# Norms between the stages of a four-stage transformer kernel: where Pool's copies, the bias, the statistics' banks and the idle products stand

**Profiler page.** How to read it: one execution, slowest core, us unless ns; L and a number is a source line. 1 busy time by engine, 2 the same in 40 slices (tenths; PEclk the granted TensorE clock), 3 DMA queues, 4 the chain that set the end, 5 groups by cost and what they waited for, 6 DMA issues and landing times.

```text
span 344.8 us, 6027 instructions; the slowest of 8 cores (342.6 to 344.8 us)
## 1 busy us (share of the span) xinstructions
PE 291.1 (84%) x2229; PEld 160.3 (46%) x2229; DVE 231.2 (67%) x624; ACT 177.9 (52%) x357; POOL 97.3 (28%) x101
## 2 busy tenths in 40 slices
PE   0598979998999999999999988778778776877872
PEld 0484436553444444444443343335567543556642
DVE  3832672267788988988891027979872697887263
ACT  1363032203317977887796712356676356667610
POOL 2532209317000000000000002566552056655210
PEclk9999999999999999999999999899999999999998
DMA  7998000000242000000000000011100001110001
GB/s 137 276 310 311 23 1 2 1 1 0 55 102 75 0 3 0 2 2 0 3 2 0 2 0 1 0 32 30 32 19 2 0 0 30 33 32 17 1 0 31
DMA packets 7085, 13.53 MB, mean 39 GB/s; under 512 B 1952, under 2 KB 3104, under 8 KB 6928
## 3 DMA queue, kind: packets, MB, share of 16 engines
q1 hardware_dynamic: 6624, 12.58, 13.1%
q10 hardware_dynamic: 432, 0.57, 0.7%
HBM read 9.08 MB, written 0.26 MB: 27 GB/s over the span
## 4 chain that ended last, share of the span: by engine, by line
PE 51%; DVE 18%; issue 11%; ACT 7%; DVEq 6%; POOL 4%; POOLq 2%; DMA 1%; ACTq 0%
PE ps L1462 11%; PE ps L1424 8%; PE ps L1285 7%; PE ps L1450 5%; PE ps L1369 3%; ACT l_p L785 3%; PE ps L1382 2%; PE ps L1652 2%; DVE ssq L1121 2%; POOLq L484 2%; DVEq L1168 2%; POOL rn L558 1%; DVE arena L1153 1%; PE ps L1471 1%; DVE arena L1136 1%
## 5 line engine op out<-in xcount | busy, mean ns | idle before, releaser
L1027 DVE TENSOR_REDUCE mx<-ps 128x1 fp32r<-128x512 f32 x128 | 81.0, 685 | 10.9 <-PE ps L1424 9.7
L686 ACT ACTIVATE arena<-ps 128x512 f32<-128x512 f32 x128 | 69.5, 597 | 15.7 <-PE ps L1450 14.1
L1285 PE MATMUL ps<-calm 128*128 128x512 bf16 x221 | 58.6, 381 | 3.0 <-ACT kT L762 2.3
L1462 PE MATMUL ps<-arena,v_aug 128*32 128x256 f32 x512 | 40.3, 390 | 0.8
L1285 PEld LDWEIGHTS ps<-calm 128*128 128x128 bf16 x221 | 19.3, 99 | 31.0 <-issue 8.2
L558 POOL TENSOR_TENSOR rn<-ssq,small 128x8 f32<-128x8 f32 x16 | 27.6, 1724 | 21.1 <-DVE ssq L1124 21.1
L1424 PE MATMUL ps<-kk,q_max 32*128 32x512 f32 x128 | 33.1, 495 | 0.0
L785 ACT ACTIVATE l_p<-ps,l_nb,l_sc 128x128 f32<-128x128 f32 x64 | 24.1, 460 | 9.3 <-DVE l_nb L1169 9.2
L550 POOL TENSOR_TENSOR o_rows<-o_nrm 128x128 f32<-128x128 f32 x3 | 1.4, 455 | 97.1 <-DVE o_nrm L1039 97.1
L1450 PE MATMUL ps<-q_exp,kk 32*128 32x512 f32 x128 | 27.7, 411 | 0.0
L1554 PE MATMUL ps<-wqkv_sb,hT 128*128 128x512 f32 x48 | 24.7, 613 | 3.5 <-ACT hT L726 2.1
(11 more groups left out here) (241 smaller groups left out, 516.8 us busy)
## 6 DMA issues: line engine op xcount, KB each, us to landing
arena<-x SPq DMA_DIRECT2D x4, 448.0 KB, 10.2
arena<-arena SPq DMA_DIRECT2D x14, 128.0 KB, 2.4
wqkv_sb<-wqkv SPq DMA_DIRECT2D x1, 1536.0 KB, 14.5
kk<-near SPq DMA_DIRECT2D x14, 64.0 KB, 2.1
fw_sb<-fw SPq DMA_DIRECT2D x1, 682.0 KB, 15.8
wa_sb<-ew_a SPq DMA_DIRECT2D x1, 640.0 KB, 10.3
wd_sb<-ew_d SPq DMA_DIRECT2D x1, 640.0 KB, 12.5
arena<-c_rot SPq DMA_DIRECT2D x1, 512.0 KB, 11.5
```

The costliest lines, as they stand in the source:

```text
L686: act.activation(prob[:, w % 3, 2 * jp + i, :], ps[:, exp_bank(m), :], ACT.Exp, scale=HD ** -0.5).then_inc(s_exp, 1)
L1027: dve.tensor_reduce(mx[:, s % 2, qt, c:c + 1], ps[:, 3 + n % 3, :], AX.X, ALU.max, negate=True).then_inc(s_amax, 1)
L1285: pe.matmul(ps[:, bank, :], calm[:, 0:P], calm[:, :], start=True, stop=True)
L1462: last = pe.matmul(ps[32 * j:32 * j + 32, 6, half], v_aug[:, kt, 4 * (s // 2) + j, :], prob[:, w % 3, j, half], start=(kt == 0 and h == 0) ...
```

**Timings so far.**

| | before |
|---|---|
| time, median of 3 | 347.47 us |
| the profiled execution's own time | 346.36 us |
| its span, slowest core | 344.8 us (cores 342.6 to 344.8) |
| granted clock of the cores | 0.982 to 0.995 |
| busy: PE, DVE, ACT, POOL | 291.1, 231.2, 177.9, 97.3 us |
| 28 to 46 us: busy PE, DVE, POOL; clock | 15.90, 9.73, 4.20; 1.00 |
| 73 to 84 us: busy PE, DVE, POOL; clock | 10.21, 9.44, 8.10; 1.00 |
| 198 to 212 us: busy PE, DVE, POOL; clock | 12.08, 6.49, 2.02; 1.00 |
| Pool's copy of sel | starts 30.11, lasts 1.03 us |
| stirs ahead of the third turn | start 200.65, nine in 2.10 us |

**Computes.**

```python
x = x + layernorm(L0_attn(layernorm(x)))   # spiking-style attention: q*k, v^T v per head, @ Wp + bp
x = x + layernorm(L0_ffn(layernorm(x)))    # top-2 of 16 experts, and a shared silu-gated unit
x = x + layernorm(L1_attn(layernorm(x)))   # 16 heads of 8, two softmaxes mixed by alpha, @ W_O.T
x = x + layernorm(L1_ffn(layernorm(x)))    # two layers of local attention (window 64) and gelu FFN

# L0_attn, tail
vv  = einsum('bhnd,bhne->bhde', v, v)
out = einsum('bhnd,bhde->bhne', q * k * scale, vv)
return out @ Wp + bp
# L0_ffn
shared = (silu(x @ sfc1.T) * (x @ sfc2.T)) @ sfc3.T
top_w, top_idx = top_k(x @ gate_w.T, 2); top_w = softmax(top_w)
dispatch[token, top_idx] += top_w          # 16 experts
moe = einsum('teh,te,edh->td', silu(einsum('td,ehd->teh', x, w1)), dispatch, w2)
return moe + shared
```

**Change tried.** Five things are done. Pool waits for DVE's last affine arithmetic before it copies the bf16 identity and the selector, and for the first 16 maxima of the second attention before its work on the local stage's tables. The bias bp is put into the banks by two TensorE products with the identity, and the output product adds to it; DVE's addition is gone and the norm reads PSUM. The outputs of the three stages go to two banks, two tiles each, and the statistics wait for each bank by itself. DVE takes the MoE stage's first product (unit 0) in the middle of the dispatch arithmetic. The turns of the second and third norm have no stir before each transpose, and five stirs instead of eight stand ahead of the third.

```diff
--- before.py
+++ after.py
@@ -491,6 +491,7 @@
 
             pool.wait_ge(s_w["moe"], LOADED["moe"])
             pool.wait_ge(s_w0, FIRST_LOADED)
+            pool.wait_ge(n_aff, 1)
             pool.tensor_copy(ident_bf[:, :], ident)
             pool.tensor_copy(sel[:, :, :], sel_f[:, :, :]).then_inc(c_moe, 1)
 
@@ -530,6 +531,7 @@
             rstd(2)
 
 
+            pool.wait_ge(s_amax, 16)
             pool.tensor_copy(band[:, :, :], band_f[:, :, :])
             H = LD // 2
             for l in range(LAYERS):
@@ -846,10 +848,16 @@
         def _(dve):
             H = LD // 2
 
-            def moments(src, var):
+            def in_banks(first, second):
+
+                return [ps[:, (first, second)[t // 2], t % 2 * P:(t % 2 + 1) * P] for t in range(T)]
+
+            def moments(src, var, ready=None, count=0):
 
                 for t in range(T):
-                    dve.bn_stats(ln_st[:, t, :], src[:, t, :])
+                    if ready is not None and t % 2 == 0:
+                        dve.wait_ge(ready, count + t // 2 + 1)
+                    dve.bn_stats(ln_st[:, t, :], src[t])
                 dve.drain()
                 for t in range(T):
                     dve.bn_aggr(ln_mv[:, t, :], ln_st[:, t, :])
@@ -865,12 +873,12 @@
                         tile.then_inc(rows, 1)
                 dve.drain()
 
-            def residual_norm(k, src, x_old, shifted, x_new, dst, var, rstd, rows):
-
-
-                moments(src, var)
+            def residual_norm(k, src, ready, count, x_old, shifted, x_new, dst, var, rstd, rows):
+
+
+                moments(src, var, ready, count)
                 for t in range(T):
-                    dve.scalar_tensor_tensor(shifted[:, t, :], src[:, t, :], ln_mv[:, t, 0:1], x_old[:, t, :],
+                    dve.scalar_tensor_tensor(shifted[:, t, :], src[t], ln_mv[:, t, 0:1], x_old[:, t, :],
                                              ALU.subtract, ALU.mult, accum_out=ln_cov[:, t:t + 1])
                 dve.drain()
                 dve.tensor_scalar(ln_cov[:, :], ln_cov[:, :], 2.0 / D, None, ALU.mult)
@@ -882,7 +890,7 @@
                 dve.drain()
                 dve.tensor_tensor(ln_ve[:, :], ln_ve[:, :], x_vk[:, :], ALU.add).then_inc(var, 1)
                 for t in range(T):
-                    dve.scalar_tensor_tensor(shifted[:, t, :], src[:, t, :], ln_rs[:, t:t + 1], x_old[:, t, :],
+                    dve.scalar_tensor_tensor(shifted[:, t, :], src[t], ln_rs[:, t:t + 1], x_old[:, t, :],
                                              ALU.mult, ALU.add)
                 dve.tensor_tensor(ln_nm[:, :], ln_mv[:, :, 0], ln_rs[:, :], ALU.mult)
                 dve.drain()
@@ -897,7 +905,7 @@
 
 
             dve.wait_ge(p_own, 16)
-            moments(x_in, p_var)
+            moments([x_in[:, t, :] for t in range(T)], p_var)
             dve.drain()
             dve.tensor_scalar(x_vk[:, :], ln_ve[:, :], 1.0, None, ALU.add)
             dve.tensor_copy(x_mu[:, :], ln_mv[:, :, 0])
@@ -952,11 +960,7 @@
             dve.tensor_tensor(vv[:, :], ps[:, 4, 0:P], blocks, ALU.mult).then_inc(s_vv, 1)
             dve.wait_ge(s_sig, 3)
             dve.tensor_tensor(sig[:, 0, :], sig[:, 0, :], sig[:, 1, :], ALU.mult).then_inc(s_qk, 1)
-            dve.wait_ge(s_oput, 1)
-            dve.tensor_tensor(xb[:, :, :], ps[:, 3, :].rearrange("p (t d) -> p t d", t=T),
-                              bp_sb[:, :].unsqueeze(1).to_broadcast([P, T, D]), ALU.add)
-            dve.drain()
-            residual_norm(1, xb, x_in, o_rows, xa, xn, a_var, a_rstd, a_rows)
+            residual_norm(1, in_banks(3, 5), s_oput, 0, x_in, o_rows, xa, xn, a_var, a_rstd, a_rows)
 
             def rows_ready(tiles):
                 dve.drain().then_inc(s_rows, tiles)
@@ -981,6 +985,14 @@
                                   top_if[:, :, i].unsqueeze(2).to_broadcast([P, T, EXPERTS]), ALU.is_equal)
             dve.drain()
             dve.wait_ge(s_topw, 1)
+            def unit(n):
+
+                dve.wait_ge(s_silu, n + 1)
+                if n >= 2:
+                    dve.wait_ge(s_down, n - 1)
+                dve.tensor_tensor(hid[:, n % 2, :], ps[:, 3 + n % 2, :], act_h[:, n % 2, :], ALU.mult)\
+                    .then_inc(s_hid, 1)
+
             for i in range(2):
                 dve.tensor_tensor(disp[:, 2 + i, :, :], disp[:, i, :, :],
                                   top_w[:, i, :].unsqueeze(2).to_broadcast([P, T, EXPERTS]), ALU.mult)
@@ -991,6 +1003,7 @@
             E = EXPERTS
 
             dve.tensor_copy(disp_p[:, :, 0:E], disp[:, 0, :, :])
+            unit(0)
             dve.drain()
             dve.tensor_tensor(disp[:, 1, :, :], disp[:, 0, :, :], disp_p[:, :, 0:E], ALU.subtract)
             dve.drain()
@@ -999,14 +1012,9 @@
             dve.tensor_tensor(disp_p[:, :, 2 * E:3 * E], disp[:, 1, :, :], disp_p[:, :, E:2 * E], ALU.subtract)\
                 .then_inc(s_disp, 1)
 
-            for n in range(UNITS):
-                dve.wait_ge(s_silu, n + 1)
-                if n >= 2:
-                    dve.wait_ge(s_down, n - 1)
-                dve.tensor_tensor(hid[:, n % 2, :], ps[:, 3 + n % 2, :], act_h[:, n % 2, :], ALU.mult)\
-                    .then_inc(s_hid, 1)
-            dve.wait_ge(s_down, UNITS)
-            residual_norm(1, ps[:, 7, :].rearrange("p (t d) -> p t d", t=T), xa, o_rows, xb, xn, s_var, s_rstd, s_rows)
+            for n in range(1, UNITS):
+                unit(n)
+            residual_norm(1, in_banks(7, 6), s_down, UNITS - 1, xa, o_rows, xb, xn, s_var, s_rstd, s_rows)
 
 
             def remainder(kind):
@@ -1058,8 +1066,7 @@
                     output(s - 1)
             dve.wait_ge(s_att, G - 1)
             rows_ready(T)
-            dve.wait_ge(s_lout, 1)
-            residual_norm(3, ps[:, 1, :].rearrange("p (t d) -> p t d", t=T), xb, o_rows, xc, y, s_var, s_rstd, s_rows)
+            residual_norm(3, in_banks(1, 3), s_lout, 0, xb, o_rows, xc, y, s_var, s_rstd, s_rows)
 
 
             def half_moments(l, h):
@@ -1268,11 +1275,9 @@
 
         @block.tensor
         def _(pe):
-            def turn(src, dst, rows=None, count=0, idle=None):
+            def turn(src, dst, rows=None, count=0):
 
                 for t in range(T):
-                    if idle is not None:
-                        stir(idle, 1)
                     if rows:
                         pe.wait_ge(rows, count + (t + 1))
                     last = pe.transpose(dst[:, t * P:(t + 1) * P], src[:, t, :], ident)
@@ -1330,20 +1335,24 @@
             for t in range(T):
                 last = pe.matmul(ps[:, 4, 0:P], v_rows[:, t, :], v_rows[:, t, :], start=(t == 0), stop=(t == T - 1))
             last.then_inc(s_vvps, 1)
-            stir(0, 1)
+            pe.wait_ge(s_w["norm"], LOADED["norm"])
+            for bank in (3, 5):
+                pe.matmul(ps[:, bank, 0:2 * P], ident, bp_sb[:, :].unsqueeze(1).to_broadcast([P, 2, D]),
+                          start=True, stop=False, skip_group_check=True)
             pe.wait_ge(s_vv, 1)
             pe.matmul(ps[:, 4, P:2 * P], vv[:, :], w0[:, 3, :], start=True, stop=True).then_inc(s_vvwps, 1)
             stir(0, 1)
             pe.wait_ge(s_vvw, 1)
             pe.wait_ge(s_qk, 1)
             for t in range(T):
-                last = pe.matmul(ps[:, 3, t * P:(t + 1) * P], sig[:, 0, t * P:(t + 1) * P], vvw[:, :],
-                                 start=True, stop=True)
-            last.then_inc(s_oput, 1)
+                last = pe.matmul(ps[:, (3, 5)[t // 2], t % 2 * P:(t % 2 + 1) * P], sig[:, 0, t * P:(t + 1) * P],
+                                 vvw[:, :], start=False, stop=True, skip_group_check=True)
+                if t % 2 == 1:
+                    last.then_inc(s_oput, 1)
 
             def turn_rows(k, src):
 
-                turn(src, ps[:, 0, :], s_rows, tiles_before(k), idle=5).then_inc(s_turned, 1)
+                turn(src, ps[:, 0, :], s_rows, tiles_before(k)).then_inc(s_turned, 1)
 
 
             stir(0, 10)
@@ -1366,9 +1375,11 @@
                 pe.wait_ge(s_hid, n + 1)
                 for t in range(T):
 
-                    last = pe.matmul(ps[:, 7, t * P:(t + 1) * P], hid[:, n % 2, t * P:(t + 1) * P], wd_sb[:, n, :],
-                                     start=(n == 0 and t == 0), stop=(n == UNITS - 1), skip_group_check=True)
-                last.then_inc(s_down, 1)
+                    last = pe.matmul(ps[:, (7, 6)[t // 2], t % 2 * P:(t % 2 + 1) * P],
+                                     hid[:, n % 2, t * P:(t + 1) * P], wd_sb[:, n, :],
+                                     start=(n == 0 and t % 2 == 0), stop=(n == UNITS - 1), skip_group_check=True)
+                    if t == T - 1 or n == UNITS - 1 and t % 2 == 1:
+                        last.then_inc(s_down, 1)
 
             for n in range(UNITS):
                 if n == 2:
@@ -1522,14 +1533,15 @@
                     pe.wait_ge(*free)
                     turn_output(s - 1)
                     free = (s_onrm, s)
```

(9 more changed lines are left out.)

**Outcome.** Faster: a run takes 1.6% less time than it did.

The changed kernel takes 341.33 us (median of 4 runs: 340.94, 341.09, 341.58 and 359.60), against 347.25 us, the median of the kernel before over all its runs: 5.9 us less. The 359.60 is a run in which two cores had a granted clock of 0.90; over the other runs the ratio is 0.9836, 95% interval 0.9813 to 0.9859. The profiled execution took 341.09 us with a span of 339.6 us on its slowest core (core 0; the others 337.4 to 338.8), at granted clocks of 0.987 to 0.995.

What follows compares the result with a forecast made beforehand. TensorE bounds the long stages, but the change acts on the chain of waits between them; 0.8 + 0.65 + 1.1 + 1.65 + 1.6 = 5.8 us takes 347.47 to 341.7, taken as 342.0, range 340.3 to 344.3.

Steps and rivals of the forecast that it cites:

- five passages: Between the stages: before attention 0.8, first norm 0.65, MoE 1.1, second norm 1.65, third norm 1.6 us.
- gains that would be lost: Whole kernel: 342.0 taken instead of 341.7 us, as some may be lost where DMA or stirs end a wait.
- Pool (GpSimd) beside DVE: Before attention, moving Pool's copy gives 0.8 us; in the second norm, tiles without Pool's table work give 1.1, plus 0.1.
- The third turn: Third norm: with five stirs ahead and none between, the last transpose ends near 202.7 instead of 203.84: 1.15 us.
- The second PSUM banks: Norms: half of the statistics run before the last product; 0.45 us each in second and third, within 1.1 in first.
- The first norm: First norm: 1.1 us from DVE's bias addition gone and two banks, less 0.45 for TensorE's bias products: net 0.65.
- the price of TensorE's bias products: First norm: two products, 0.43 us each, outlast DVE's product with the mask and hold up the next product by 0.45.
- The other side: First norm: DVE's bias addition (0.69 us with drain) goes and half the statistics run before the last product: together 1.1.
- The MoE stage: MoE: with the unit ahead, the down product starts near 50.8 instead of 51.87; the stage behind is TensorE bound: 1.1 us.
- its danger: Behind several passages: fewer stirs lower the granted clock, attention starts at half rate, time becomes 350 us; slower given 0.03.
- the second turn: Second norm: four normalised tiles took 2.19 us beside Pool's table work, 1.11 without: 1.1, plus 0.1 for a small operation.

**Why the prediction was right.**

**The sum.** The forecast was 342.0 us, from a sum of 5.8 us over five passages, and 341.33 was measured, 5.9 us less than before. The cause is that in each passage between two stages the operations wait for one another, one after the other, so that what leaves this chain reaches the end. Cut at the same operations, the two traces differ by 0.81 us in the arithmetic ahead of the first sigmoid, 0.93 in the first norm, 0.92 in the MoE stage, 1.58 in the second norm and 1.57 in the third, together 5.8, and by less than 0.2 in the long stages between and behind them. That the sum of 5.8 came out to the tenth is in part luck: the first norm gave 0.28 us more than its term, the MoE stage and the two later norms together 0.28 less. And 342.0 had taken off 0.3 for gains that would be lost, and none was.

**The largest cause, Pool (GpSimd) beside DVE, forecast at 0.8 us in the three-column arithmetic and 1.2 in the second norm.** Right. With Pool's copies and table work alone put back to where they had stood, DVE's three-column product took 0.90 us for 0.16 and the four normalised tiles 2.18 us for 1.12, and the two stretches grew by 0.81 and 1.18 us: 2.0 of the 5.8. The small product has two inputs in SBUF, and it ended at 31.31 us, right behind Pool's copy, which had begun before it, at 31.29. The Trainium skill, "SBUF — State Buffer", section "Who interferes with whom", has DVE and GpSimd share a port pair that one instruction holds to its end, for DVE instructions with two SBUF inputs beside a GpSimd one that reads, and for tensor_scalar in its two-port mode; this end, 0.02 us behind Pool's, agrees. That a port is what holds DVE up is the page's reason; the runs show that Pool's work beside it does. The tiles read SBUF as well, and lasted 490 to 769 ns each beside Pool's products of 0.4 to 0.7 us, against 341 to 347 without. DVE's maxima from PSUM ran beside the same table work after the change and none of the 128 lasted over 0.70 us, as the forecast had it: moved there, the work cost nothing (120.62 us for the attention stage with it and without).

**The third turn, the transposes behind the second attention, forecast at 1.15.** Right: 1.17. Eight stirs (products with a zero tile, there to fill TensorE's waits) ahead and one before each transpose held up transposes whose rows had been ready; put back alone, they made the stretch from the attention's last rows, att, to the copy of the turned tiles 2.25 us instead of 1.07.

**The second PSUM banks, which let half of a norm's statistics start under the last product, forecast at 0.45 a norm.** Slightly less: 0.38 to 0.40, from a kernel whose statistics waited for both banks. The Trainium skill, "PSUM — Partial Sum Buffer", section "PSUM bank collisions raise a hardware error", wants DVE kept off a bank that TensorE writes, which is why it takes two; statistics beside a product were hardly slower here, 0.94 us for 0.89, and no run read the bank being written.

**The first norm, forecast at a net 0.65.** The step that was mis-sized is the price of TensorE's bias products: they were taken to hold up the next product's result by 0.45 us, and the copy of that result began only 0.21 later behind the first sigmoid (4.92 us for 4.71). Part of them fitted under DVE's masked product: the next product began 0.31 us later (4.50 for 4.19), and then took 0.38 for 0.49. The other side, 1.1 for DVE's bias addition and the earlier statistics, came to 1.14 from the start of the output product to bn_aggr (1.77 us for 2.91), so the net was 0.93. With DVE's addition put back the stretch was 1.00 longer.

**The MoE stage, forecast at 1.1 for DVE's first unit product ahead of the end of the dispatch table.** Mis-sized as well, 0.92: the first down product did start 1.08 us sooner behind the turn's copy, but with the unit's product ahead of them the dispatch parts came late. TensorE waited 0.28 us for them, and took them up 1.24 us behind the start of the down product instead of 1.09. The forecast took that chain to be in time. With the unit's product put back alone the stage was 1.00 us longer, at a clock of 0.81; at 1.00 no trace has it, only the spans of 12 cores, longer by 1.45.

**What the forecast had as its danger**, a fall of the granted clock with fewer stirs, did not come: in the changed kernel it was 1.00 on all eight cores in all three passages, and 1.00 there too on cores that ran it with these stirs put back. The clock of 0.81 that later runs had on many cores came to the kernel before as well as to the changed ones, so it doesn't speak for the stirs.

**What the forecast could not tell apart.** It put the second turn down to Pool alone. That holds: in the kernel before, DVE's slowed tiles were the pace and the stirs were hidden. Taking the stirs out there gave nothing beside slow tiles (6.81 us for 6.82), but 0.21 once the tiles were quick.

**What to carry to other kernels.**

Where one engine's short chain stands between two stages, look for what runs beside it and slows it: here, copies and table work of GpSimd belonged beside DVE's reductions from PSUM, not beside its norms on SBUF. Split the last product of a stage over two banks if the first reader can begin on one. Count filler products in front of a wait as work with a length, which grows when the clock falls: they cost as soon as the chain that they fill for gets shorter than they are.

**What had not been expected of the hardware.**

A stream of Pool's products did not lock DVE out, it set its pace. In the kernel before, Pool's products on core 2 in the second norm, and the transposes that start as soon as DVE has written a tile (timeline):

```profile
78.25 0.73 POOL L538 TENSOR_TENSOR rot<-arena,qks_sb 128x256 f32<-128x256 f32 x1
...
78.93 0.88 POOL L541 TENSOR_TENSOR rot<-arena,qks_sb 128x128 f32<-128x128 f32 x2
...
79.75 0.75 POOL L538 TENSOR_TENSOR rot<-arena,qks_sb 128x256 f32<-128x256 f32 x1
```

```profile
79.11 0.33 PE L1278 MATMUL ps<-mats,xn 128*128 128x128 f32 x1 [0.62 <-DVE xn L862]
...
79.53 0.33 PE L1278 MATMUL ps<-mats,xn 128*128 128x128 f32 x1
...
79.94 0.33 PE L1278 MATMUL ps<-mats,xn 128*128 128x128 f32 x1
...
80.64 0.33 PE L1278 MATMUL ps<-mats,xn 128*128 128x128 f32 x1
```

Pool's products end at 78.98, about 79.4 (the first of the pair), 79.81 and 80.50 us, and the transposes start at 79.11, 79.53, 79.94 and 80.64: each transpose starts 0.13 to 0.16 us behind one of Pool's ends. Pool itself is not slowed, its product of 256 columns lasts 0.73 to 0.75 us here and 0.73 with DVE at its maxima from PSUM. So in this stretch DVE's delay goes by the length of Pool's instructions; no run changed that length. And filler sized at a clock of 1.00 became the bound at 0.81: 25 stirs took 6.74 us for 5.56, and the first turn's copy began 2.43 us after the first tile did, against 1.54.
